# Packed codes of an MLP loaded from POOL's queue instead of SyncE's

## The edit

`load_codes` moves, line for line, from SyncE's stream to POOL's. On SyncE, chunk 0 was issued after the last early weights, and the others as soon as the pace (1.5 halves a group) and the decode of chunk n - 2 allowed, ahead of the weights that the same turn loads. On POOL, chunk 0 is issued when the last tile's slots are ready, before that tile's 8 scatters; chunks 1 and 2 behind the store of group 0's results, and each later one behind the store of the group that its pace names. The bytes, the buffers, the waits on the decode and VectorE's program are as they were.

```diff
--- before.py
+++ after.py
@@ -299,34 +299,13 @@
                 sp.dma_start(wgu_s[i].rearrange("p a b -> p (a b)"), wgu[q]).then_inc(w_loaded[i], 16)
                 sp.dma_start(wd_s[i].rearrange("p a b -> p (a b)"), wd[q]).then_inc(w_loaded[i], 16)
 
-            def load_codes(n):
-
-                which, c, i = n // 4, n % 4, n % 2
-                if n >= 2:
-                    sp.wait_ge(dec_done, n - 1)
-                if which < 2:
-                    src, scales = ((gpk, gsc), (upk, usc))[which]
-                    sp.dma_start(pk[i].bitcast(i32), src[:, c * QC:(c + 1) * QC]).then_inc(pk_loaded[i], 16)
-                    sp.dma_start(sc[i], scales[:, c * QC:(c + 1) * QC].unsqueeze(1).to_broadcast([8, 16, QC])).then_inc(pk_loaded[i], 16)
-                else:
-                    sp.dma_start(pk[i].bitcast(i32).rearrange("p (a b) -> p a b", b=DM), dpk[:, 2 * c:2 * c + 2, :]).then_inc(pk_loaded[i], 16)
-                    for a in range(2):
-                        sp.dma_start(sc[i][:, a * DM:(a + 1) * DM],
-                                     dsc[8 * (2 * c + a):8 * (2 * c + a) + 8, :].unsqueeze(1).to_broadcast([8, 16, DM])).then_inc(pk_loaded[i], 16)
-
             for q, tile, early in ((0, 1, True), (1, 2, True), (2, 2, True), (3, 3, True), (6, 3, True), (12, 4, True), (4, 1, False),
                                    (5, 2, False), (7, 4, False), (8, 5, False), (9, 6, False), (10, 7, False)):
                 sp.wait_ge(st_mm if early else yT_mm, tile)
                 load_pair(q)
             sp.wait_ge(yT_mm, T)
             load_pair(11)
-            for n in range(NEARLY):
-                load_codes(n)
-            n = NEARLY
             for g in range(NG):
-                while n < NQ and 2 * (n - 2) < 2 * NEARLY + g * PACE:
-                    load_codes(n)
-                    n += 1
                 for q in (2 * g + NS - 1, 2 * g + NS):
                     if NS <= q < E // 2:
                         load_pair(q)
@@ -382,8 +361,26 @@
 
 
             pool.wait_ge(xin_zeroed, 16)
+            def load_codes(n):
+
+                which, c, i = n // 4, n % 4, n % 2
+                if n >= 2:
+                    pool.wait_ge(dec_done, n - 1)
+                if which < 2:
+                    src, scales = ((gpk, gsc), (upk, usc))[which]
+                    pool.dma_start(pk[i].bitcast(i32), src[:, c * QC:(c + 1) * QC]).then_inc(pk_loaded[i], 16)
+                    pool.dma_start(sc[i], scales[:, c * QC:(c + 1) * QC].unsqueeze(1).to_broadcast([8, 16, QC])).then_inc(pk_loaded[i], 16)
+                else:
+                    pool.dma_start(pk[i].bitcast(i32).rearrange("p (a b) -> p a b", b=DM), dpk[:, 2 * c:2 * c + 2, :]).then_inc(pk_loaded[i], 16)
+                    for a in range(2):
+                        pool.dma_start(sc[i][:, a * DM:(a + 1) * DM],
+                                     dsc[8 * (2 * c + a):8 * (2 * c + a) + 8, :].unsqueeze(1).to_broadcast([8, 16, DM])).then_inc(pk_loaded[i], 16)
+
             for t in range(T):
                 pool.wait_ge(slots_ready, t + 1)
+                if t == T - 1:
+                    for n in range(NEARLY):
+                        load_codes(n)
                 for k in range(TOPK):
                     pool.indirect_dma_start(xin, bass.IndirectOffsetOnAxis(scatter8[:, t, k:k + 1], 0), h[:, t, :], None,
                                             bounds_check=SLOTS - 1, oob_is_err=False).then_inc(scattered, 16)
@@ -395,6 +392,7 @@
                 pool.dma_start(xg[g % NX], xin[4 * CAP * g:4 * CAP * (g + 1), :].rearrange("(q p) c -> p q c", p=P))\
                     .then_inc(xg_loaded[g % NX], 16)
 
+            n = NEARLY
             pool.wait_ge(scattered, 16 * T * TOPK)
             for g in range(NX):
                 load_rows(g)
@@ -404,6 +402,9 @@
                 pool.wait_ge(ob_ready, g + 1)
                 pool.dma_start(yex[4 * CAP * g:4 * CAP * (g + 1), :].rearrange("(q p) c -> p q c", p=P), ob[g % 3])\
                     .then_inc(ob_stored[g % 3], 16)
+                while n < NQ and 2 * (n - 2) < 2 * NEARLY + g * PACE:
+                    load_codes(n)
+                    n += 1
 
             for i in range(3):
                 pool.wait_ge(ob_stored[i], 16 * len(range(i, NG, 3)))
```

## The program it belongs to

```python
# layer 0, experts
inp = xin[:, :CAP]                       # 64 experts x 64 slots x 256
h = silu(einsum('ech,ehi->eci', inp, wg)) * einsum('ech,ehi->eci', inp, wu)
out = einsum('eci,eih->ech', h, wd)
...
# layer 1, MLP
low = W_packed & 15
high = W_packed >> 4 & 15
vals = NVFP4_LUT[stack([low, high], axis=-1)] * scales     # once for gate, up and down
gate, up = einsum('th,nh->tn', xt, Wg), einsum('th,nh->tn', xt, Wu)
gelu = tanh(0.7978845608028654 * (gate + 0.044715 * gate ** 3)) * gate * 0.5 + gate * 0.5
out = einsum('tn,hn->th', gelu * up, Wd)
```

## Baseline

| | |
|---|---|
| time, median of 3 runs | 750.76 us (746.9 to 755.35) |
| profiled execution, its own time | 753.73 us |
| its span | 751.9 us |
| PE, DVE, ACT, POOL busy | 77%, 62%, 39%, 36% |
| q1 (SyncE's queue), share of 16 engines | 17.3%, 41.29 MB |
| q0 (POOL's queue), share of 16 engines | 10.6%, 21.00 MB |
| DVE idle until scales or codes had landed, 193 to 300 us | 38.1 us (usc 20.5, dsc 13.4, gsc 4.2) |
| PE idle until DVE's hidden product, 193 to 300 us | 25.6 us |
| PE idle until rows of the experts had landed, 193 to 300 us | 29.0 us, of which 21.6 us before the first |

### One profiled run, no edit

The page is one execution under the profiler, slowest core; times in us unless marked ns, Lnnn a source line. Parts: engine busy times, 40 slices in busy tenths (PEclk is TensorE's granted clock), DMA queues, the critical chain, the costliest instruction groups (busy, mean ns, idle before and its releaser), DMA issues.

```text
span 751.9 us, 9071 instructions
## 1 busy us (share of the span) xinstructions
PE 579.0 (77%) x3013; PEld 429.8 (57%) x3028; DVE 464.7 (62%) x973; ACT 290.1 (39%) x911; POOL 267.3 (36%) x305
## 2 busy tenths in 40 slices
PE   2996999871475547842778887878887899998996
PEld 0553777651253325721456655656665678887885
DVE  5638466737854426067878888898585356745444
ACT  2654555521142233313636746557465321110110
POOL 1226417777421121468354462511010335620000
PEclk9998999965597678866889999999999999999999
DMA  8600236421389896422120321400000000000000
GB/s 315 271 1 0 70 114 214 162 82 51 96 260 284 257 298 244 147 69 77 35 57 14 45 45 12 56 1 1 0 1 1 0 1 1 1 1 28 1 1 28
DMA packets 27342, 62.86 MB, mean 84 GB/s; under 512 B 6371, under 2 KB 9617, under 8 KB 26784
## 3 DMA queue, kind: packets, MB, share of 16 engines
q1 hardware_dynamic: 18592, 41.29, 17.3%
q0 software_dynamic: 8704, 21.00, 10.6%
HBM read 48.63 MB, written 17.83 MB: 88 GB/s over the span
## 4 chain that ended last, share of the span: by engine, by line
PE 51%; DVE 19%; DMA 8%; issue 8%; ACT 8%; POOL 4%; SPq 1%; POOLq 0%; DVEq 0%; ACTq 0%
PE bank L1101 44%; ACT arena L615 3%; POOL arena L415 2%; DMA arena<-in_usc 2%; DVE arena L1051 2%; PE bank L1333 2%; DVE arena L1010 2%; DMA arena<-in_dsc 2%; PE bank L1452 2%; DMA arena<-expert_in 2%; POOL expert_in L388 1%; DVE arena L999 1%; DVE arena L965 1%; ACT arena L633 1%; DMA expert_out<-arena 1%
## 5 line engine op out<-in xcount | busy, mean ns | idle before, releaser
L1101 PE MATMUL bank<-arena 128*128 128x256 f32 (+9 forms) x1769 | 374.6, 401 | 38.7 <-DMA arena<-in_wmod 8.3
L1101 PEld LDWEIGHTS bank<-arena 128*128 128x128 f32 (+4 forms) x1784 | 251.0, 191 | 122.1 <-issue 73.3
L415 POOL DMA_INDIRECT arena<-expert_out,arena x64 | 76.0, 1187 | 18.8 <-issue 18.2
L388 POOL DMA_INDIRECT expert_in<-arena x64 | 64.4, 1006 | 46.6 <-DVE arena L854 28.0
L713 ACT ACTIVATE arena<-bank 128x512 f32<-128x512 f32 x32 | 19.2, 599 | 114.0 <-PE bank L1101 114.0
L1082 DVE TENSOR_TENSOR arena<-arena,bank 128x512 f32<-128x512 f32 x32 | 22.0, 687 | 57.7 <-ACT arena L713 57.7
L615 ACT ACTIVATE arena<-bank,arena 128x128 f32<-128x128 f32 x128 | 45.2, 380 | 23.6 <-DVE arena L1003 23.6
L1101 PE MATMUL bank<-h_hi,gu_hi 128*128 128x512 f32 x128 | 51.5, 402 | 0.5 <-ACT arena L716 0.5
L1101 PE MATMUL bank<-h_low,gu_hi 128*128 128x512 f32 x128 | 51.2, 400 | 0.0
L441 POOL TENSOR_TENSOR low<-arena,gu_hi 128x128 fp32r<-128x128 f32 x64 | 29.7, 495 | 60.4 <-DVE dn_hi L1014 60.4
L1101 PE MATMUL bank<-h_hi,low 128*128 128x512 f32 x128 | 50.6, 395 | 0.0
(11 more groups left out here) (198 smaller groups left out, 990.4 us busy)
## 6 DMA issues: line engine op xcount, KB each, us to landing
arena<-in_wgu SPq DMA_DIRECT2D x32, 384.0 KB, 6.3
arena<-in_wd SPq DMA_DIRECT2D x32, 192.0 KB, 12.1
expert_in<-arena SPq DMA_DIRECT2D x1, 4096.0 KB, 23.4
arena<-expert_in POOLq DMA_DIRECT2D x16, 256.0 KB, 7.7
expert_out<-arena POOLq DMA_DIRECT2D x16, 256.0 KB, 7.5
arena<-in_w SPq DMA_DIRECT2D x1, 2048.0 KB, 9.3
arena<-in_wmod SPq DMA_DIRECT2D x1, 1536.0 KB, 14.8
arena<-in_w_in SPq DMA_DIRECT2D x1, 1288.0 KB, 8.6
```

The costliest lines, as they stand in the source:

```text
L388: pool.indirect_dma_start(xin, bass.IndirectOffsetOnAxis(scatter8[:, t, k:k + 1], 0), h[:, t, :], None, bounds_check=SLOTS - 1, oob_is_err ...
L415: pool.indirect_dma_start(gath[t % 2][:, k, :], None, yex, bass.IndirectOffsetOnAxis(gather8[:, t, k:k + 1], 0), bounds_check=SLOTS - 1, o ...
L1101: return pe.matmul(o, lhsT, rhs, start=start, stop=stop, **kw)
```

## A guess before measuring

The prediction took transfers to set the pace in the sixteen expert groups between 193 and 297 us. Its terms, +12 +1.5 -9, gave about +5 us, hence 756 us, range 744 to 771.

## Measured

Slower: a run takes 3.2% more time than it did.

The changed kernel takes 777.06 us (median of 10 runs, 769.67 to 778.19), against 751.67 us for the kernel before, timed beside it. The ratio is 1.0319, with a 95% interval of 1.0281 to 1.0356: slower by 3.2%. The profiled execution took 772.51 us; its span is 770.6 us, 18.7 us above the span before.

A forecast was written before the change was run, and what follows sets the result against it.

The forecast's parts named there:

- Late chunk 1: Start of the expert groups: chunk 1 lands at about 218 us, VectorE wants it at 205 us; 12 us lost.
- Two issues before the last scatters: Before the experts: two issues of chunk 0 on POOL ahead of the last scatters cost 1.5 us.
- Faster landing in the full stretch: Among the experts: a chunk needs 9 us instead of 16 to 18; some 9 us back over two or three chunks.
- The rival that was named: POOL's shared queue: a chunk takes 11 us, five later chunks lose 3 us more each; 770 us; slower by over 1%: 0.40.
- The rival on the fast side: Experts: the empty quarter of 275 to 285 us and its like fill up; near 740 us; faster by over 1%: 0.17.

## Looking back

### Why the prediction was wrong

The main cause of the 3.2% is the place of the loads in POOL's stream, not POOL's queue: the loads of the codes now wait until a group's result is evicted. With the loads on POOL's queue, two chunks early and the others issued ahead of that wait, the kernel took 747.92 us; with only these others moved behind the wait, 767.72 us; with chunk 1 behind it too, which is the change, 777.06 us, against 751.67 us before. With the loads left on SyncE's queue, but behind the same wait and behind the group's weights, it took 772.17 us. Freed chunk buffers lay idle for 51.9 us in all after the change, 3.6 us before, and DVE's waits for scales grew from 38.1 to 58.0 us.

The prediction was 756 us, in a range of 744 to 771 us, as the sum of three terms: 12 us for a late chunk 1, 1.5 us for two issues ahead of the last scatters, and 9 us given back because a chunk lands sooner on a queue without weights.

- **Late chunk 1, 12 us: right.** DVE waited 12.97 us for it, the second hidden product came 14.2 us late (222.78 against 208.59 us; 1.1 us of it was there at the first), and moving chunk 1 alone behind the first result cost 12.4 us on SyncE's queue (759.78 to 772.17 us) and 9.3 us by the medians on POOL's (767.72 to 777.06 us).

The timeline of DVE after the change, with the wait in brackets:

```profile
205.60 0.35 DVE L947 TENSOR_TENSOR arena<-arena,bank 128x192 f32<-128x192 f32 x1 [2.23 <-ACT arena L597]
218.93 0.43 DVE L920 TENSOR_SCALAR arena<-arena 128x512 int16<-128x512 int16 x1 [12.97 <-DMA arena<-in_gsc]
...
222.78 0.35 DVE L947 TENSOR_TENSOR arena<-arena,bank 128x192 f32<-128x192 f32 x1
```

- **Two issues before the last scatters, 1.5 us: right.** The first hidden product came 1.13 us later (205.60 against 204.47 us).
- **Faster landing in the full stretch, 9 us back: about right in size, the reason only in part.** From issue to decode the median of chunks 4 to 9 fell from 16.6 to 10.8 us. The lag of the hidden products behind the kernel before fell by 7.2 us between the fourth (22.4 us) and the twelfth (15.2 us). But with the loads kept on SyncE's queue, behind the same wait and behind weights, the median fell as well, to 12.2 us with chunk 1 early. So 4.4 of the 5.8 us came there without a queue free of weights.
- **The step that failed is that this was the whole sum.** The wait for the result was priced once, at chunk 1, and then set against shorter transfers over "two or three chunks". It stands before every chunk from 1 to 11, and pays only where the queue was long. Where SyncE's queue was short before, there was nothing to give back: chunk 3 (9.0 us from issue to decode before) and chunk 11 (6.4 us). At chunk 3 the lag rose from 15.7 to 22.4 us, after 1.5 us at chunk 2. In the last two groups it rose from 15.4 to 24.7 us.

The timeline of DVE at the last chunk, after the change:

```profile
306.96 0.35 DVE L947 TENSOR_TENSOR arena<-arena,bank 128x192 f32<-128x192 f32 x1
315.52 0.43 DVE L920 TENSOR_SCALAR arena<-arena 128x512 int16<-128x512 int16 x1 [8.21 <-DMA arena<-in_dsc]
```

And the same decode before the change, which follows its hidden product at once:

```profile
291.58 0.35 DVE L946 TENSOR_TENSOR arena<-arena,bank 128x192 f32<-128x192 f32 x1
291.85 0.42 DVE L919 TENSOR_SCALAR arena<-arena 128x512 int16<-128x512 int16 x1
```

The wait alone does not explain that last rise. With the loads on SyncE's queue and behind the same wait, the last two groups lost 2.0 us (chunk 1 early) and 2.7 us (chunk 1 late), not 9.3. What differs is what the chunk travels with: on POOL's queue chunk 11 travels beside the loads of the next stage, which SyncE issues 1.5 us behind it:

```profile
305.63 0.60 POOL L374 DMA_DIRECT2D arena<-in_dpk  x1
307.15 0.34 SPq L315 DMA_DIRECT2D arena<-in_w  x1
```

The chunk took 9.9 us to its decode, against 5.2 and 5.4 us where it was issued ahead of those loads on their own queue. So this part belongs to the lateness together with POOL's queue, as far as one profile of each kernel tells.

The sum that the trace gives, in lag of the hidden products, is +14.2 (chunk 1 and the start), +8.2 (chunks 2 and 3), -7.2 (middle), +9.5 (the end, with chunk 11); that is 24.7 us. The results' last store and its landing take 6.1 us less than before (from the last hidden product to the first gather, 12.9 us before and 6.8 us after): before, the loads of the next stage went out 10.7 us ahead of the last store (291.17 and 301.90 us), after, 18.0 us ahead of it (307.15 and 325.12 us). So 18.6 us remain, the profiled difference. Against the prediction's +12 +1.5 -9, the terms that it lacked are the +8.2 us at chunks 2 and 3 and 3.4 us net at the end.

- **The rival that was named** (770 us, because codes, rows and stores share POOL's queue so tightly that a chunk takes 11 us) had nearly the time and the transfer's length (10.8 us), but the wrong cause. With the loads on that queue and ahead of the wait, chunks 4 to 9 took a median of 12.1 us from issue to decode, longer than that, and the kernel was 0.7% faster than before. What counts is the time from a freed buffer to its decode, issue delay and transfer together. For chunks 4 to 9 it was 96.2 us in sum before and 92.5 us after; for chunks 2, 3, 10 and 11 it was 37.7 us before and 64.1 us after.
- **The rival on the fast side** (740 us, if the empty quarter of the transfer engines from 275 to 285 us filled up) had its condition met and not its outcome: the share there rose from 0.73 to 0.95. The empty time had moved to the front, where the three stretches of 10 us from 205 to 235 us have shares of 0.50, 0.50 and 0.53, against 0.65, 1.03 and 1.04 before. With the loads on POOL's queue and ahead of the wait the share stayed at 0.99 or above in each such stretch from 215 to 285 us, and the kernel took 747.92 us.

Open: with the place held behind the result, POOL's queue costs 7.9 us more than SyncE's (767.72 against 759.78 us). In the traces 3.0 us of it come from two chunks issued before the last scatters, and most of the rest appears at the last chunk, which travels beside the loads of the next stage on POOL's queue and ahead of them on SyncE's. No run takes these loads away, or sets the wait alone without the weights in front, so how the 7.9 us divide stays open.

The Trainium skill, page "DMA: Bandwidth & Descriptors", section "Anatomy of one DMA — SWDGE (gpsimd) path", says that DMA engines do not wait on semaphores, and that any wait happens on the issuing sequencer before dispatch. The trace agrees: the changed kernel's chunk 3 is issued only 0.7 us behind a store that waited 15.69 us for its result, though its buffer had been free for 7.1 us.

### What to carry to other kernels

A prefetch belongs in the stream as soon as its buffer is free, whichever queue carries it. Behind an unrelated wait, a load with only two buffers becomes a link of the chain that produces that wait, and the idle buffer time (51.9 us here, 3.6 us before) shows it before any transfer time does. It is a sign and not a price: with the loads on SyncE's queue, behind the wait and with chunk 1 early, 42.9 us of idle buffer time went with a loss of 7.2 us. When a load is moved, price two things for each chunk, the delay of its issue and the backlog it escapes, expect no gain for the chunks whose queue was short, and look at what the later load then travels beside. If another queue is wanted, put the loads ahead of the waits there: the same queue gave 747.92 us with the loads ahead of the wait and 767.72 us with them behind it.

### What the runs showed of the hardware

Transfers of one queue can be passed by those of another. With the chunks on POOL's queue and ahead of the wait, they took 12.1 us instead of 16.6 us in the median of chunks 4 to 9, and what they passed came later: from issue to landing the weights of gate and up took a median of 13.3 us instead of 8.7 us. In the full stretch the transfer engines moved no more than before. One window of that kernel; columns: stretch, length, busy us of PE, PEld, DVE, ACT, POOL, PEclk, DMA share, GB/s:

```profile
225.00:235.00 10.00, 8.55 (x59) 5.51 (x60) 6.44 (x15) 3.15 (x8) 2.65 (x4) 0.67 1.05 288
```

Before it was 289 GB/s at a share of 1.04 in this stretch. Over the whole of 215 to 285 us the rate was 299 GB/s against 279 GB/s before, because the kernel before has stretches with a share of 0.73 to 0.92. The Trainium skill, page "DMA: Bandwidth & Descriptors", section "Queues, rings and completion order", says that each DMA engine goes round robin between the queue rows that have work for it, packet by packet. The trace agrees: the chunks do not wait for the whole backlog of weights, the weights take longer, and the rate of the full stretch stays.

An issue does not always take the same time. On SyncE's queue before the change an issue of `wd` (L300) took 2.69 us at 227.22 us, behind seven issues within 5.3 us, and 0.43 us at 208.16 us, when the queue was short. After the change the longest on that line was 1.34 us, at 255.03 us. That the length of the queue does this fits these rows; no run isolates it.
